# Eight-batch gated cross-attention and routed experts: order of batch 4's load, of the frames and placements of the operand stacks, of the first statistics, and the engine that finishes batch 6

**Profiler page.** The page is one execution under the profiler, slowest core; times in us unless marked ns, Lnnn a source line. Parts: engine busy times, 40 slices in busy tenths (PEclk is TensorE's granted clock), DMA queues, the critical chain, the costliest instruction groups (busy, mean ns, idle before and its releaser), DMA issues.

```text
span 185.5 us, 4782 instructions
## 1 busy us (share of the span) xinstructions
PE 158.3 (85%) x1589; PEld 93.9 (51%) x1590; DVE 138.2 (75%) x368; ACT 103.9 (56%) x242; POOL 109.5 (59%) x214
## 2 busy tenths in 40 slices
PE   7978987228996798699999999999999999997960
PEld 2534233103543464266657665676666566665650
DVE  4769998046899889769977886997798672047894
ACT  2324077306866787586667666666666666531330
POOL 7477887022165864969498958419435841982840
PEclk9999999957999999999999999999999999999998
DMA  5867445841243233533332144113003001300002
GB/s 164 178 168 129 107 104 94 110 118 41 61 114 89 59 84 92 200 88 79 89 126 57 32 121 129 42 34 115 5 32 97 22 0 34 113 28 4 0 14 71
DMA packets 19670, 15.06 MB, mean 81 GB/s; under 512 B 2352, under 2 KB 18240, under 8 KB 19520
## 3 DMA queue, kind: packets, MB, share of 16 engines
q1 hardware_dynamic: 18168, 13.70, 28.7%
q10 hardware_dynamic: 1480, 1.07, 1.9%
HBM read 6.22 MB, written 1.07 MB: 39 GB/s over the span
## 4 chain that ended last, share of the span: by engine, by line
PE 54%; DVE 15%; SPq 7%; issue 5%; DMA 3%; POOL 3%; ACT 1%; DVEq 0%; POOLq 0%; ACTq 0%
PE o_ps L1238 13%; PE peak_ps L1188 11%; PE y_ps L1335 10%; DVE negmax L864 6%; SPq L275 6%; PE peak_ps L1421 2%; PE st_ps L1198 2%; PE post_ps L1283 2%; DMA ctxT<-in_ctxT 2%; PE post_ps L1255 2%; PE front_ps L1145 1%; PE post_ps L1277 1%; PE post_ps L1270 1%; SPq L288 1%; PE post_ps L1264 1%
## 5 line engine op out<-in xcount | busy, mean ns | idle before, releaser
L864 DVE TENSOR_REDUCE negmax<-peak_ps 128x2 f32<-128x512 f32 x128 | 82.0, 684 | 15.2 <-PE peak_ps L1188 14.5
L681 ACT ACTIVATE probs<-st_ps 128x512 f32<-128x512 f32 x128 | 70.9, 593 | 38.6 <-PE st_ps L1198 38.1
L1188 PE MATMUL peak_ps<-stack 62*128 62x256 bf16 x256 | 42.5, 274 | 15.0 <-DVE negmax L864 12.7
L1198 PE MATMUL st_ps<-stack 64*128 64x256 bf16 x256 | 41.9, 274 | 0.0
L1188 PEld LDWEIGHTS peak_ps<-stack 62*128 62x128 bf16 x256 | 17.5, 94 | 37.9 <-DVE negmax L864 27.6
L1238 PE MATMUL o_ps<-probs,vaug 128*32 128x256 f32 x512 | 35.1, 393 | 0.0
L532 POOL TENSOR_TENSOR masked<-x2T,mask 128x512 f32<-128x512 f32 x24 | 27.5, 1159 | 0.7 <-DMA mask<-mask_scr 0.7
L1335 PE MATMUL y_ps<-weT,masked 128*128 128x128 f32 x176 | 24.3, 281 | 0.0
L1335 PEld LDWEIGHTS y_ps<-weT,masked 128*128 128x128 f32 x176 | 21.4, 192 | 1.3 <-POOL masked L532 0.8
L1238 PEld LDWEIGHTS o_ps<-probs,vaug 128*32 128x32 f32 x512 | 13.5, 110 | 10.7 <-issue 3.9
L1198 PEld LDWEIGHTS st_ps<-stack 64*128 64x128 bf16 x256 | 17.7, 94 | 1.9 <-ACT probs L681 0.8
(11 more groups left out here) (175 smaller groups left out, 254.4 us busy)
## 6 DMA issues: line engine op xcount, KB each, us to landing
stack<-parts SPq DMA_DIRECT2D x92, 64.0 KB, 2.1
mask<-mask_scr SPq DMA_DIRECT2D x6, 512.0 KB, 3.8
stack<-frame SPq DMA_DIRECT2D x8, 128.0 KB, 3.7
x_sb<-in_x SPq DMA_DIRECT2D x6, 128.0 KB, 2.6
out<-res SPq DMA_DIRECT2D x6, 128.0 KB, 2.0
ctxT<-in_ctxT SPq DMA_DIRECT2D x5, 128.0 KB, 2.6
weT<-in_weT SPq DMA_DIRECT2D x2, 256.0 KB, 3.3
stack<-mT SPq DMA_DIRECT2D x20, 4.0 KB
```

Source lines behind the costliest of these rows:

```text
L681: nc.scalar.activation(probs[:, s], st_ps[s % 2][:], ACT.Exp, scale=SCALE).then_inc(exp_ready, 1)
L864: nc.vector.tensor_reduce(negmax[:, half, :, r, p], peak_ps[s % 2][:].rearrange("z (t k) -> z t k", t=TILES), axis=AX.X, op=ALU.max, negat ...
L1188: made = nc.tensor.matmul(peak_ps[s % 2][:, t * SEQ:(t + 1) * SEQ], stack[batch % STACKS][rows, 0, pair, t * P:(t + 1) * P], stack[batch % ...
L1198: made = nc.tensor.matmul(st_ps[s % 2][:, t * SEQ:(t + 1) * SEQ], stack[batch % STACKS][rows, 1, pair, t * P:(t + 1) * P], stack[batch % S ...
```

**Starting point.**

| | before |
|---|---|
| median of 3 runs | 188.53 us (188.48 to 189.18) |
| profiled execution | 187.27 us, its span 185.5 us |
| TensorE busy / VectorE / ScalarE / GpSimd | 85% / 75% / 56% / 59% |
| mean granted TensorE clock | 0.977 of full |

**Computes.**

```python
xn = layernorm(x)                                  # x: (8, 256, 128)
Q, K, V = xn @ Wq.T + bq, ctx @ Wk.T + bk, ctx @ Wv.T + bv
attn = softmax(Q @ K.T / sqrt(8))                  # 16 heads, 256 x 256 each
x = x + tanh(g_xattn) * ((attn @ V) @ Wo.T + bo)
t = layernorm(x).reshape(2048, 128)
probs = softmax(t @ wg); idx = argmax(probs)       # one expert of 8 per token
loc = cumsum(one_hot(idx)) - one_hot(idx)          # over all 2048 tokens
mask = one_hot(idx) * (loc < 256)
y[token] = probs[token, idx] * (t[token] @ W[idx].T + b[idx])   # where kept
x = x + tanh(g_ffn) * y
```

**Change tried.** The load of batch 4 is issued in slot -6 instead of slot -1, ahead of the placements of batch 2, which move some slots later; the loads of batches 5 to 7 and all first statistics from batch 3 on come one slot earlier. The frames of the third and fourth buffer move from slots -3 and -1 to slots 1 and 13. The projections of batch 3 come one slot earlier and its placements later, and slot -3 has one idle matmul instead of three. GpSimd writes the results of batch 6 by two operations per tile, and VectorE's order at the end changes.

```diff
-    statistics1=-30, norm1=-29, ...
+    statistics1=-31, norm1=-29, ...
-ZEROS = {-8: 1, -6: 2, -5: 3, -4: 2, -3: 3}
+ZEROS = {-8: 1, -6: 2, -5: 3, -4: 2, -3: 1}
...
-          ("place0", 2): -5, ("place1", 2): -4, ("place2", 2): -4, ("place3", 2): -3, ("place4", 2): -3, ("place5", 2): -2,
-          ("norm1", 3): -6, ("locate", 0): 17, ("kept", 0): 17}
-LATE = {3: -9, 4: -1, 5: 7, 6: 15, 7: 23}
+          ("place0", 2): -4, ("place1", 2): -3, ("place2", 2): -2, ("place3", 2): -1, ("place4", 2): 0, ("place5", 2): 1,
+          ("place0", 3): 3, ("place1", 3): 5, ("place2", 3): 6, ("place3", 3): 7, ("place4", 3): 7, ("place5", 3): 8,
+          ("norm1", 3): -6, ("turn_xn", 3): -3, ("xnT", 3): -3, ("project_qk", 3): -2, ("qk", 3): -2,
+          ("locate", 0): 17, ("kept", 0): 17}
+LATE = {3: -9, 4: -6, 5: 6, 6: 14, 7: 22}
...
-                if slot in (-3, -1):
-                    frame_stack(2 if slot == -3 else 3)
+                if slot in (1, 13):
+                    frame_stack(2 if slot == 1 else 3)
...
             store_out(4)
+            sp.wait_ge(res6_ready, TILES)
+            sp.dma_start(out[:, 6 * TILES:7 * TILES], res[:, 6]).then_inc(stored, DMA)
             for t in range(TILES):
                 sp.wait_ge(res7_ready, t + 1)
                 sp.dma_start(out[:, 7 * TILES + t], res[:, 7, t]).then_inc(stored, DMA)
-            sp.wait_ge(res6_ready, TILES)
-            sp.dma_start(out[:, 6 * TILES:7 * TILES], res[:, 6]).then_inc(stored, DMA)
...
+            def final6(t):                                  # on GpSimd
+                wait(pool, gate_ready, 6)
+                wait(pool, sum6_done, 0, 4 * t + 4)
+                nc.gpsimd.tensor_scalar(sum6[:, t], sum6[:, t], gate[:, 6, t:t + 1], 0.0, ALU.mult, ALU.add).then_inc(scaled6, 1)
+                pool.wait_ge(scaled6, t + 1)
+                nc.gpsimd.tensor_tensor(res[:, 6, t], sum6[:, t], x2[:, 6, t], ALU.add).then_inc(res6_ready, 1)
...
             add_picked6(0)
+            final6(0)
             pool.wait_ge(chosen_f_ready, 1)
             add_picked6(1)
+            final6(1)
...
+            last_gate()                                     # on VectorE
             add_picked7(0)
-            last_gate()
-            final6(0)
             final7(0)
-            final6(1)
+            final(5, 1)
             add_picked7(1)
             final7(1)
-            final(5, 1)
```

**Outcome.** Change in run time: -3.1%.

| | before | after |
|---|---|---|
| median | 188.86 us (188.48 to 192.04, 4 runs) | 183.12 us (182.35 to 183.22, 4 runs) |
| ratio | | 0.9694, 95% interval 0.9652 to 0.9735 |
| profiled execution | 187.27 us, span 185.5 | 183.05 us, span 181.2 |
| mean granted TensorE clock | 0.977 | 0.989 |

The kernel is 5.7 us faster by the medians and 4.3 us by the spans of the two profiled executions. One of the four runs of before, 192.04 us, was a slow one, which the ratio leaves out; without it the median of before is 188.53 us and the gain 5.4 us. The profiled execution of before lies low: in later executions of the same kernel the span ran from 185.0 to 188.5 us with granted clocks from 0.977 down to 0.949.

A forecast was written before the change was run, and what follows sets the result against it. The prediction took the kernel to be bound first by a transfer, batch 4's load. 7.1 + 1.5 + 0.8 + 0.3 = 9.7 us off 188.5 gave 178.8, forecast as 179.0 us, range 176.8 to 182.0.

The forecast's parts named there:

- The wait for batch 4's load: Before the peaks at 40.74, TensorE's 7.12 us wait goes, as the load lands near 26 us; 7.1 us off.
- The clock behind the wait: In the 3.1 us behind the wait, at granted clock 0.53, work should take about half the time: 1.5 us more off.
- The frames moved out of the way are first needed eight slots later: Frames moved behind batch 4's load are first needed eight slots later; no loss was put in the sum for them.
- Its rival: Early load delays placements of batches 1 and 2; TensorE waits at slots 0 and 8; about 189.5 us; slower 0.02.
- The end: At the end VectorE is the chain and loses two results of batch 6: about 0.8 us off.
- The statistics away from the residual: Taking the statistics out of the residual's slot may bring 0.3 us more over five batches.

**Why the prediction was wrong.**

The forecast was 179.0 us, range 176.8 to 182.0; 183.12 was measured. The direction and the main gain were right, and two losses were left out of the sum. Places are given below by value groups: the values take 16 matmuls at a time, four such groups per batch, 32 in all.

- **The wait for batch 4's load: right.** Before, TensorE stood 7.12 us because VectorE sat in statistics whose load SyncE issued only at 35.11. After, it is issued at 21.56, behind ten placements, and the wait is gone. The forecast had it behind eleven or so, at about 22 us, and took 7.1 us off.
- **The clock behind the wait: right.** The forecast took 1.5 us off for a granted clock of 0.53. A value group there fell from 1.93 to 1.07 us; wait and clock together gave 8.31 us between the second and the fourth group, against 8.6 expected; 1.2 us of it lie beyond the wait itself.
- **"The frames moved out of the way are first needed eight slots later": the step that failed, and the main cause of the miss.** It nearly holds for the third buffer: its frames go out in slot 1 and its first peaks are in slot 8. The fourth buffer's frames went from slot -1 to slot 13, and its first peaks are in slot 16. SyncE's queue runs behind: TensorE begins slot 13 at 53.10, SyncE issues these frames at 56.55 and the second of two near 57.15; such a frame takes 3.3 to 4.0 us to land; TensorE wants them at 59.14 and starts at 61.17. That is a wait of 2.04 us, and behind it the granted clock falls once more, so that 3.64 us of the 8.31 are given back between value groups 8 and 12 (20.72 us instead of 17.08). With these frames issued four slots earlier and nothing else changed, the same stretch took 17.10 us, the clock of 55 to 70 us was 1.00 instead of 0.89, and the kernel took 180.73 us: 2.4 us less than the whole change. That is still 1.7 us above the forecast; the front below accounts for up to 1.4 of them. The diff showed the slot, and the forecast gave one distance for both pairs of frames. Its rival, a wait for the stacks of batches 1 and 2, also looked at the wrong deadline.
- **The front: a term left out.** The first value matmuls start 1.39 us later than before (28.82 against 27.43). Batch 3's first statistics moved one slot ahead, GpSimd's chain with them, and its 0.94 us memset of the value buffer, formerly started after VectorE's cast of the third quarter, now stands beside it. In the two traces the cast ends within 0.02 us of GpSimd's instruction. VectorE's casts and then GpSimd's row of work, before the change:

```profile
23.10 0.55 DVE L871 CAST mneg<-negmax 128x8 bf16<-128x8 f32 x1
...
26.28 1.03 DVE L871 CAST mneg<-negmax 128x8 bf16<-128x8 f32 x1
```

```profile
23.02 0.61 POOL L473 CAST parts<-rest 128x512 bf16<-128x512 f32 x1
...
24.82 0.94 POOL L401 MEMSET vaug<- 128x1024 f32 x1
...
25.91 1.38 POOL L409 MEMSET kept<- 128x1536 bf16 x1
```

  and after it:

```profile
23.37 1.49 DVE L883 CAST mneg<-negmax 128x8 bf16<-128x8 f32 x1
...
27.49 0.58 DVE L883 CAST mneg<-negmax 128x8 bf16<-128x8 f32 x1
```

```profile
22.79 1.15 POOL L480 TENSOR_TENSOR parts<-rest,parts 128x512 bf16<-128x512 f32 x1
23.89 0.95 POOL L404 MEMSET vaug<- 128x1024 f32 x1
...
27.44 0.61 POOL L467 CAST parts<-qk 128x512 bf16<-128x512 f32 x1 [1.09 <-ACT qk L663]
```

  Before, the cast at 23.10 ends at 23.65 with GpSimd's cast (23.63), and the one at 26.28 ends at 27.31 with the memset of `kept` (27.29). After, the cast at 23.37 ends at 24.86 with the memset of the value buffer (24.84), 1.49 us for work that takes 0.17 in the same trace at 20.11. The Trainium skill, in "SBUF — State Buffer", section "Who interferes with whom", says that VectorE's casts in a two-port mode and GpSimd share one pair of ports, that it is an exclusive lock and that the loser blocks for the whole instruction. The trace agrees, as each long cast ends with an instruction of GpSimd, and it shows more: the cast lost twice in a row, first to the subtraction that ends at 23.94, then to the memset that started while it waited. With the two memsets moved six slots later the cast took 0.61 us and the start was 0.46 us earlier. The other part is ScalarE: the copies of batch 3's projection now stand ahead of its exponentials, and the peaks wait 1.29 us for them. With both parts undone (with two more idle matmuls, and the frames early) the first value matmuls start at 27.53 and the kernel took 179.69 us.
- **The end: right in size.** The forecast took 0.8 us; from the last value group to the end the traces have 23.87 and 23.11 us, 0.76 less.
- **The statistics away from the residual: at most 0.2 us.** The forecast had 0.3 us over five batches; in the trace of before three slots held both. From value group 4 to value group 8, where the first of them lies, it is 16.40 us before and after, though TensorE's wait for VectorE in that slot fell from 1.39 to 0.74 us. Around the third, between groups 14 and 15, it is 0.23 us less after; no run moved these statistics alone. With only the load and the frames moved, the clock fell behind that first slot (a wait of 1.36 us, then a value group of 1.94 us), so a shared slot can cost more than its wait.
- **Whose gain it is.** With the load moved alone the kernel took 183.83 us and waited 3.73 us for the next transfer in the same queue; with the frames moved too (the fourth buffer's to slot 9) it took 182.81 and waited 2.08 us; in the whole change, with the placements drawn apart as well, no wait is left there. The load alone thus gives most of the gain: 4.8 us between the second and the fourth value group, and a ratio of 0.978 (0.968 to 0.988) whose interval overlaps the whole change's 0.969 (0.965 to 0.974). The rest of the change shows its worth only with the fourth buffer's frames early: 180.73 us against 182.81 for load and frames alone. The forecast took the load's move for the whole cause, and the frames moved only "out of the way"; the queue's backlog had to go too for the full 8.3 us.

The sum, by spans: -8.31 (wait and clock), +1.39 (front), +3.64 (frames of the fourth buffer and the clock behind them), -0.22 (middle), -0.76 (end): -4.26, of 4.3 measured. The main cause of the faster kernel is the removed wait of 7.12 us for batch 4's load; the main cause of its falling short of the forecast is the new wait of 2.04 us for the fourth buffer's frames, 3.64 us with the clock behind it. What stays open is the 1.1 to 1.4 us between this and the medians; the spans of before alone vary by more, from 185.0 to 188.5 us.

**What to carry to other kernels.**

When a transfer is put off to clear a queue, write down for every one of them the slot of its first reader and the issue time plus the landing time that the trace shows, not for the first alone: three slots of some 2 us were too few for a frame that SyncE issued some 3.5 us after TensorE had begun the same slot, and that landed 3.3 to 4.0 us later. A wait at the head of a full queue hides the waits behind it; moving one transfer shows the next. And where engines go in step, a small move upstream (here one slot of statistics) can lay an instruction of GpSimd beside one of VectorE that then waits for it.

**What the runs showed of the hardware.**

- **Time in the queue adds up.** A placement of 64 KB holds SyncE's queue for some 0.6 to 0.7 us (10 in 6.60 us after the change, 22 in 15.91 us before) and lands after 2.1; the DMA engines were busy 0.66 of the time while TensorE waited for the load. The Trainium skill, in "DMA: Bandwidth & Descriptors" on issuing engines, calls the time to start a transfer usually small beside the transfer. Here the times to start added up: with only the load moved, a transfer of 4 KB that TensorE waited for was issued at 38.15, behind 2.46 us of frames among others, and took 1.87 us itself.
- **The clock's price comes on top and varies.** Behind TensorE's wait of 7.12 us before the change the granted clock was 0.53 over 3.1 us, near the lower of its two levels (1.2 and 2.4 GHz), and a value group took 1.93 us; it was 0.53 over 3.1 us behind the 3.73 us with only the load moved, and 0.51 over 3.4 us behind the new wait of 2.04 us (1.71 us for the group). Behind a wait of 1.30 us it fell to 0.50 over 3.0 us in the trace with the early frames, and stayed at 1.00 behind the like wait of 1.29 us in the changed kernel. Four executions with the early frames had mean clocks from 0.988 to 0.998 and spans from 177.6 to 179.8 us.
- **A waiting cast can lose twice.** VectorE's cast, begun at 23.37 while GpSimd's subtraction ran (until 23.94), did not get in before GpSimd's next instruction and ended with it.
